# Extra full-array matmuls in the score steps of an attention and expert kernel

## The chip, the cores and the metric

The kernel runs on one core of one Trainium2 chip. The metric is the device time of one launch in microseconds (us). The engines of the core are PE (TensorE: matrix products from SBUF into the eight PSUM banks), DVE (VectorE), ACT (ScalarE), POOL (GpSimd) and SP (SyncE, which issues most DMAs). PE's array runs at one of two clocks, 1.2 GHz or 2.4 GHz; the profile shows which of the two was granted as 0.50 or 1.00 of full speed.

## The reference, cut to what matters

```
x = hidden_states                       # (8, 512, 256), fp16
x = x + layernorm(attn(layernorm(x)))   # 16 heads of 16, causal
x = x + layernorm(ffn(layernorm(x)))    # 8 experts, the top 2 of each token

attn: q = (x wq' + bq) / 4, k = x wk' + bk, v = x wv' + bv
      p = softmax(q k' + mask) over keys, in fp32;  out = (p v) wo' + bo
ffn:  logits = x Ws + bs, softmax over the 2 largest
      y_e = (silu(x Wg_e) * (x Wu_e)) Wd_e, summed with these two weights
```

## The kernel before, in words

The launch has three stages, one block each: attention (with routing and the preparation of the expert weights), experts, combine. The change lies in the attention stage alone.

Attention goes over 8 batch items b and, in each, over 4 groups g of 4 heads: 32 groups, `grp = 4 * b + g`. Each group is cut into 12 score steps, i = 0 to 11 (`NF`). In a step PE does two kinds of score matmuls, each over the 16 dimensions of one head, padded to 32 rows of the array:

- `scores_kq` (L938): the scores of this group with keys on the partitions, into one of two banks (`ST_BANK`). ACT takes their exponential into `pT` (L569), POOL zeroes the masked corner (L471), and `values` (L969) multiplies `pT` by v into `PV_BANK`: matmuls of 128 rows, but only 17 columns each.
- `scores_qk` (L929): the scores of the group two ahead, with queries on the partitions, into one of two other banks (`S_BANK`). DVE reduces each row to its maximum (L680), which `add_maxima` (L949, L952) later folds into q on PE.

The two kinds of a step use different rows of the array. Every group also projects q, k and v three groups ahead (`project_q` L905 in steps 1 and 2, `project_k` L912 in steps 3 and 4, `project_v` L921 in step 5), and `add_maxima` runs in steps 6 and 7. For b >= 1 a "chain" of the batch item before hangs on fixed steps: transposes of the attention output (group 0, steps 7 and 8), the output projection `project_out` (L979; group 1, steps 0 and 2), transposes of the normalised rows (group 2, step 11), `logits` (group 3, step 1) and `ranks` (group 3, step 8). The transposes of the next item's input stand in group 0, steps 10 and 11.

PE's queue is strictly in this written order. It goes on to a step when ACT has freed the score bank (`p_ready`) and DVE the other one (`s_max`):

```
for i in range(NF):
    pe.wait_ge(p_ready, NF * grp + i + 1)
    scores_kq(g, i)
    if ahead:
        pe.wait_ge(s_max, NF * (grp + 2) + i - 1)
        scores_qk((g + 2) % G, i)
```

So ACT and DVE may be up to two steps apart from PE. `Q_BANK`, `K_BANK` and `M_BANK` are shared by the projections and the chain; a table `USE` numbers the uses of each in order, `k_filled` and `m_filled` count the fills by PE, and `k_taken` and `m_taken` the reads by ACT or DVE. `K_BANK` holds in turn k (steps 3 and 4, taken by ACT after the exponential of step 5), half of the output projection, `logits` and `ranks`; `M_BANK` holds v (step 5, taken by DVE in step 7), transposes and the other half of the output projection.

After the last group there is a rest of the chain, without scores; then the experts stage, whose matmuls use all 128 rows, and combine, which has no matmul.

Of the kernel before, what the change touches and what calls it, by code (L numbers as in the profile page):

```python
# [18 lines left out]
G, J = 4, 4  # L19
# [121 lines left out]
def attention(nc, sb, sem, spare, bank, keep, x, wq, wk, wv, wo, bq, bk, bv, bo, ws, bs, wg, wu, wd,  # L141
# [3 lines left out]
    ident = keep["ident"]  # L145
    stack = ExitStack()
    with stack:
# [3 lines left out]
        wo_sb = sb(stack, "wo_sb", [P, KD, D], F16)  # L151
# [57 lines left out]
        PV_BANK, Q_BANK, K_BANK, M_BANK = bank[4], bank[5], bank[6], bank[7]  # L209
# [22 lines left out]
        k_filled, k_taken = sem("k_filled"), sem("k_taken")  # L232
        m_filled, m_taken = sem("m_filled"), sem("m_taken")
# [32 lines left out]
        AT_LOGITS, AT_RANKS = (3, 1), (3, 8)  # L266
        VALUES_AT = {8: (0, 1), 9: (2, 3), 10: (4, 5), 11: (6,)}
        LATE_AT = {0: (7,), 2: (8, 9), 3: (10, 11)}

        AT_TAKE_ATT, AT_TAKE_V = 4, 7  # L270
        AT_NEXT_NORM = ((0, 0), (0, 1), (0, 1), (0, 2), (0, 3), (0, 5), (0, 6))
# [6 lines left out]
        def uses_of():  # L278

            q, k, m = [], [], [("xnT", 0)]  # L280
            for g in range(G - 1):
                q.append(("q", g))
                k.append(("k", g))
                m.append(("v", g))
            q.append(("max", 0))
            for b in range(B + 1):
                for g in range(G):
                    grp, chain = G * b + g, b > 0
                    project = grp + 3 <= LAST
                    if chain and g == 1:  # L290
                        k.append(("y0", b - 1))
                        m.append(("y1", b - 1))
                    if chain and g == 3:
                        k.append(("logits", b - 1))
                    if project:
                        q.append(("q", grp + 3))
                        k.append(("k", grp + 3))
                        m.append(("v", grp + 3))
                    if grp + 1 <= LAST:
                        q.append(("max", grp + 1))  # L300
                    if chain and g == 0:
                        m.append(("attT", b - 1))
                    if g == 0 and b < B - 1:
                        m.append(("xnT", b + 1))
                    if chain and g == 2:
                        m.append(("xn2T", b - 1))
                    if chain and g == 3:
                        k.append(("ranks", b - 1))
            return {key: n for bank_uses in (q, k, m) for n, key in enumerate(bank_uses)}

        USE = uses_of()
# [29 lines left out]
        with nc.Block() as block:  # L341
# [547 lines left out]
            def _(pe):  # L889
                mm = nc.tensor.matmul  # L890
# [11 lines left out]
                def project_q(grp, k):  # L902
                    if k == 0:
                        pe.wait_ge(q_taken, USE["q", grp])
                    last = mm(Q_BANK[:, :], wq_sb[:, k, grp % G, :], xnT[:, k, :], start=(k == 0), stop=(k == KD - 1))  # L905
                    if k == KD - 1:
                        last.then_inc(q_filled, 1)
# [17 lines left out]
                def scores_qk(g, i):  # L925
                    (j, tiles), at = S_FILLS[i], 0
                    for qt in tiles:
                        n = P * (qt + 1)
                        last = mm(S_BANK[i % 2][:, at:at + n], qT[32 * j:32 * j + 32, g, P * qt:P * (qt + 1)],  # L929
                                  kT[32 * j:32 * j + 32, g, 0:n], start=True, stop=True)  # L930
                        at += n
                    last.then_inc(s_mm, 1)

                def scores_kq(g, i):
                    (j, tiles), at = FILLS[i], 0
                    for kt in tiles:
                        n = T - P * kt
                        last = mm(ST_BANK[i % 2][:, at:at + n], kT[32 * j:32 * j + 32, g, P * kt:P * (kt + 1)],  # L938
                                  qT[32 * j:32 * j + 32, g, P * kt:T], start=True, stop=True)
                        at += n  # L940
                    last.then_inc(st_mm, 1)

                def add_maxima(grp, half):

                    g = grp % G
                    if half == 0:
                        pe.wait_ge(s_max, NF * (grp + 1))
                        pe.wait_ge(q_taken, USE["max", grp])
                        mm(Q_BANK[:, :], ident[:, :], qT[:, g, :], start=True, stop=False)  # L949
                    else:  # L950
                        for t in range(QT):
                            last = mm(Q_BANK[:, P * t:P * (t + 1)], nmax[:, g % 2, t, :], ident[:, :],  # L952
                                      start=False, stop=(t == QT - 1))
                        last.then_inc(q_filled, 1)
# [37 lines left out]
                def ranks(b):  # L992
# [8 lines left out]
                        last = mm(TOTAL, ones[:, :], both[:, s, :], start=(s == 0), stop=(s == QT - 1))  # L1001
                    last.then_inc(k_filled, 1)

                def batch(b, first, in_last):
                    for g in range(G):
                        grp = G * b + g
                        ahead, project, chain = grp + 2 <= LAST, grp + 3 <= LAST, not first

                        pe.wait_ge(q_taken, USE["max", grp] + 1)
                        if ahead:  # L1010
                            pe.wait_ge(q_taken, USE["q", grp + 2] + 1)
                            pe.wait_ge(k_taken, USE["k", grp + 2] + 1)
# [6 lines that stand above are left out]
                            if grp:  # L1019
                                for n in LATE_AT.get(i, ()):  # L1020
                                    values(grp - 1, n)
                            for n in VALUES_AT.get(i, ()):
                                values(grp, n)
                            if project:
                                if i == AT_Q[0] and g == 1:
                                    pe.wait_ge(m_taken, USE["xnT", b + 1] + 1)
                                if i in AT_Q:
                                    project_q(grp + 3, AT_Q.index(i))
                                if i in AT_K:
                                    project_k(grp + 3, AT_K.index(i))  # L1030
                                if i == AT_V:
                                    project_v(grp + 3)
                            if i in AT_MAXIMA and grp < LAST:
                                add_maxima(grp + 1, AT_MAXIMA.index(i))
                            if chain:
                                if (g, i) == AT_ATT_T[0]:
                                    pe.wait_ge(att_out, grp)
                                if (g, i) in AT_ATT_T:
                                    transpose4(("attT", b - 1), att, (AT_ATT_T.index((g, i)),))
                                if (g, i) in AT_Y:  # L1040
                                    project_out(b - 1, AT_Y.index((g, i)))
                                if (g, i) == AT_XN2_T:
                                    pe.wait_ge(xn2_ready, b)
                                    transpose4(("xn2T", b - 1), xn2, range(KD))
                                if (g, i) == AT_LOGITS:
                                    logits(b - 1)
                                if (g, i) == AT_RANKS:
                                    ranks(b - 1)
                            if not in_last:
                                if (g, i) == AT_NEXT_T[0]:  # L1050
                                    pe.wait_ge(xn_ready, b + 2)
                                if (g, i) in AT_NEXT_T:
                                    transpose4(("xnT", b + 1), xn, (AT_NEXT_T.index((g, i)),))
# [26 lines left out]
                for b in range(B):  # L1080
                    batch(b, b == 0, b == B - 1)
                for at in sorted(LATE_AT):
                    for n in LATE_AT[at]:
                        values(LAST, n)
# [519 lines left out]
```

## Time and profile before

| what | us |
|---|---|
| median of 3 runs (lowest, highest) | 1024.5 (1023.63, 1026.18) |
| the profiled execution's own time | 1025.51 |
| its span, first to last instruction | 1023.8 |
| batch loop of attention (from the first step to the end of the last) | 36.6 to 527 |
| experts' matmuls | 573 to 958.5 |
| mean granted clock of PE over the span | 0.698 |

"Busy" counts a matmul to its modelled end, some 0.17 us after its last column has gone in, so that a busy PE is not PE at its peak. The distance between the starts of two matmuls that stand behind one another is the better measure of what one costs. In the rows below, L numbers are lines of the kernel; "xN" is a count; a time in brackets is how long the engine stood idle before, with what released it. Ahead of 19.1 us the record of the clock has no entry and the profile shows 1.00 there; the spacing of the matmuls is that of 1.2 GHz.

### The profile page before, as it was taken

The numbers are of one execution on the slowest core, as the hardware profiler recorded it, in microseconds if no ns is written. First come the engines' busy times: TensorE is split into PE (matmuls) and PEld (weight loads), VectorE is DVE, ScalarE is ACT, GpSimd is POOL, SyncE is SP. The second block draws the span as 40 slices with busy tenths as digits, with TensorE's granted clock in tenths as the row PEclk, the third lists the DMA queues.
The fourth block names the chain that finished last, engine by engine and source line by source line (L and its number), as shares of the span: only waits on it lengthen the run. The fifth ranks groups of instructions, "written<-read, shape, count | busy, mean of one in ns | idle before, by whom it ended". The sixth has DMA issues, their size and how long they took to land. (4 is left out here: it accounts for less than half of the span.)

```text
span 1023.8 us, 22660 instructions
## 1 busy us (share of the span) xinstructions
PE 835.0 (82%) x6684; PEld 479.6 (47%) x6685; DVE 683.5 (67%) x2640; ACT 554.0 (54%) x1006; POOL 368.4 (36%) x427
## 2 busy tenths in 40 slices
PE   3588787799999999999950599999999999999400
PEld 1122323233333333333330477787777787778300
DVE  5676798798888888888845255555555555555265
ACT  4588777656655655666530254455545445445144
POOL 3665655653425344351653112121121211212124
PEclk9555555555555555555555699999999999999755
DMA  5433322110100001010101411011111101101077
GB/s 154 129 119 105 105 93 84 46 35 14 40 2 27 27 22 33 6 38 1 43 19 40 135 49 46 31 46 31 46 44 33 46 31 46 46 31 42 20 250 242
DMA packets 52754, 61.45 MB, mean 60 GB/s; under 512 B 5264, under 2 KB 39696, under 8 KB 52688
## 3 DMA queue, kind: packets, MB, share of 16 engines
q1 hardware_dynamic: 46896, 46.14, 15.0%
q0 software_dynamic: 5792, 14.49, 4.0%
q8 instruction: 34, 0.56, 0.2%
q14 instruction: 32, 0.26, 0.1%
HBM read 37.71 MB, written 22.90 MB: 59 GB/s over the span
## 5 line engine op out<-in xcount | busy, mean ns | idle before, releaser
L569 ACT ACTIVATE pT<-bank 128x512 f16<-128x512 f32 (+1 forms) x384 | 200.6, 531 | 160.9 <-PE bank L938 159.2
L680 DVE CUSTOM_DVE_ANT_0 unused<-bank,mask 128x384 f16<-128x384 f32 (+3 forms) x512 | 234.4, 483 | 73.3 <-PE bank L929 71.4
L938 PE MATMUL bank<-qT,kT 32*128 32x384 f16 (+3 forms) x512 | 203.0, 449 | 23.3 <-ACT pT L569 23.2
L929 PE MATMUL bank<-kT,qT 32*128 32x384 f16 (+3 forms) x512 | 201.8, 448 | 16.1 <-DVE nmax L680 15.3
L1369 PE MATMUL bank<-xT,gu_part 128*128 128x256 f16 (+1 forms) x1716 | 202.0, 276 | 5.0 <-issue 4.1
L1217 POOL DMA_INDIRECT expert_rows<-y_sb,dest x78 | 74.9, 960 | 321.1 <-DVE y_sb L1329 309.2
L1369 PEld LDWEIGHTS bank<-xT,gu_part 128*128 (+1 forms) x1716 | 167.1, 101 | 40.0 <-issue 14.1
L1391 PE MATMUL bank<-wd_part,h 128*128 (+1 forms) x1404 | 171.8, 273 | 3.3 <-ACT h L1250 0.5
L1391 PEld LDWEIGHTS bank<-wd_part,h 128*128 128x128 f16 (+1 forms) x1404 | 126.1, 97 | 39.4 <-issue 17.8
L471 POOL TENSOR_SCALAR_AFFINE_SELECT pT<-pT 128x512 f16<-128x512 f16 x128 | 80.1, 637 | 155.1 <-ACT pT L569 154.6
L1310 DVE SCALAR_TENSOR_TENSOR hid<-bank,act_g 128x512 f32<-128x512 f32 (+2 forms) x156 | 86.7, 556 | 71.3 <-ACT act_g L1243 70.0
L1243 ACT ACTIVATE act_g<-bank 128x512 f32<-128x512 f32 (+2 forms) x156 | 71.1, 481 | 106.5 <-PE bank L1369 106.1
L1250 ACT ACTIVATE h<-hid 128x512 f16<-128x512 f32 (+2 forms) x156 | 81.6, 523 | 85.1 <-DVE hid L1310 77.6
L1316 DVE TENSOR_TENSOR h<-hid,h 128x512 f16<-128x512 f32 (+2 forms) x156 | 86.9, 557 | 58.0 <-ACT h L1250 49.7
L969 PEld LDWEIGHTS bank<-va,pT 128*128 128x128 f16 x1280 | 51.0, 106 | 98.3 <-issue 86.4
L938 PEld LDWEIGHTS bank<-qT,kT 32*128 32x128 f16 x512 | 41.1, 101 | 110.7 <-issue 59.2
L969 PE MATMUL bank<-va,pT 128*128 128x17 f16 x1280 | 71.5, 179 | 5.0 <-POOL pT L471 4.9
L135 POOL DMA_INDIRECT dispatch_rows<-rows,slot x64 | 63.8, 998 | 16.1 <-issue 16.1
L1329 DVE TENSOR_SCALAR y_sb<-bank,share 128x256 f32<-128x256 f32 x78 | 34.1, 479 | 49.0 <-PE bank L1391 49.0
L929 PEld LDWEIGHTS bank<-kT,qT 32*128 32x128 f16 x512 | 41.2, 102 | 44.5 <-DVE nmax L680 42.2
L458 POOL TENSOR_TENSOR gu_part<-stage,gu_part 128x1280 f16<-128x1280 f32 (+1 forms) x32 | 47.2, 1498 | 38.8 <-ACT stage L543 38.8
L680 DVE DVE_READ_ACCUMULATOR2_ANT nmax<- 128x1 f16 x512 | 42.8, 84 | 0.0
(148 smaller groups left out, 939.1 us busy)
## 6 DMA issues: line engine op xcount, KB each, us to landing
ys<-expert_rows SPq DMA_DIRECT2D x16, 512.0 KB, 4.7
stage<-wg SPq DMA_DIRECT2D x8, 688.0 KB, 4.0
stage<-wu SPq DMA_DIRECT2D x8, 688.0 KB, 4.1
stage<-wd SPq DMA_DIRECT2D x8, 640.0 KB, 4.3
xin<-dispatch_rows SPq DMA_DIRECT2D x39, 130.0 KB
out<-res SPq DMA_DIRECT2D x16, 256.0 KB, 3.3
x_sb<-x SPq DMA_DIRECT2D x8, 256.0 KB
xr_sb<-x SPq DMA_DIRECT2D x8, 256.0 KB, 3.3
```

The source lines that it names most:

```text
L471: last = gp.affine_select(out=diagonal, in_=diagonal, compare_op=ALU.is_ge, fill=0.0, base=0, pattern=[[0, J], [1, P]], channel_multiplier=-1)
L569: sc.activation(pT[:, lo:hi], ST_BANK[i % 2][:, 0:hi - lo], ACT.Exp, scale=1.0 / INV_SCALE).then_inc(p_ready, 1)
L680: last = v.tensor_tensor_reduce(out=unused[:, i % 2, at:at + n], in0=S_BANK[i % 2][:, at:at + n], in1=mask[:, T - n:T], scale=-1.0, scalar ...
L929: last = mm(S_BANK[i % 2][:, at:at + n], qT[32 * j:32 * j + 32, g, P * qt:P * (qt + 1)], kT[32 * j:32 * j + 32, g, 0:n], start=True, stop= ...
L938: last = mm(ST_BANK[i % 2][:, at:at + n], kT[32 * j:32 * j + 32, g, P * kt:P * (kt + 1)], qT[32 * j:32 * j + 32, g, P * kt:T], start=True, ...
L969: last = mm(OUT[:, qt, j, 0:HD + 1], pT[:, at:at + P], va[:, g, kt, j, :], start=(i == 0 and qt == 0), stop=(i == NF - 1 and qt == QT - 1))
L1217: gp.indirect_dma_start(out=ys_dram[:, :], in_=y_sb[j][:, t, :], in_offset=None, out_offset=bass.IndirectOffsetOnAxis(ap=dest[j][:, t:t + ...
L1250: sc.activation(h1[rows, c, cols], hid[rows, c, cols], ACT.Copy).then_inc(h1_ready, 1)
L1310: v.scalar_tensor_tensor(hid[rows, c, cols], other, HSCALE / WSCALE, act_g[rows, c, cols], ALU.mult, ALU.mult).then_inc(hid_ready, 1)
L1316: v.tensor_tensor(h2[rows, c, cols], hid[rows, c, cols], h1[rows, c, cols], ALU.subtract).then_inc(h2_ready, 1)
L1369: last = mm(dst[0:width, :], gu_part[part][:, bass.ds(col + (k * GU + at), width)], xT[j][:, k, :], start=(s == 0), stop=(s == 2 * KD - 1))
L1391: last = mm(Y_BANK[t][:, 0:D], h[0:rows, c // 2, at:at + P], wd_part[w][0:rows, bass.ds(col + c * D, D)], start=(c == 0 and s == 0), stop= ...
```

## The change

`AT_WARM_M, AT_WARM_K, WARM = 4, 7, 3` is added to the constants, and to PE's program a function that issues n matmuls of the full array: 128 rows by 128 columns of weights (`ident`) with 512 columns of `wo_sb` going through. Each overwrites the bank; nothing reads the result.

```diff
+                def keep_warm(target, n):
+                    for _ in range(n):
+                        mm(target[:, :], ident[:, :], wo_sb[:, :, :].rearrange("p k d -> p (k d)"),
+                           start=True, stop=True)
...
+                            if i == AT_WARM_M and g != 1:
+                                if project:
+                                    pe.wait_ge(m_taken, USE["v", grp + 3])
+                                keep_warm(M_BANK, WARM)
+                            if i == AT_WARM_K and project:
+                                pe.wait_ge(k_taken, USE["k", grp + 3] + 1)
+                            if i == AT_WARM_K and not project and g:
+                                pe.wait_ge(k_taken, USE[("y0" if g < G - 1 else "logits"), b - 1] + 1)
+                            if i >= AT_WARM_K and not (chain and g == 3 and i > AT_WARM_K):
+                                keep_warm(K_BANK, WARM)
+                            if i == AT_WARM_K + 2 and chain and g == 3:
+                                pe.wait_ge(m_taken, USE["v", grp + 3] + 1 if project else USE["xn2T", b - 1] + 1)
+                            if i >= AT_WARM_K + 2 and chain and g == 3:
+                                keep_warm(M_BANK, WARM)
+                            if i == 0 and g == 0 and b > 1:
+                                pe.wait_ge(k_taken, USE["ranks", b - 2] + 1)
+                            if i == 0 and (g != 1 or not chain):
+                                keep_warm(K_BANK, WARM)
```

The lines stand in PE's step loop after `add_maxima` and ahead of the chain's work. They act in steps 0, 4 and 7 to 11. Left out are step 0 of group 1 in the chain, step 4 of group 1, and step 8 of group 3 in the chain, where the bank is in use. No instruction is removed or moved on any engine.

## Rows read from the trace of the kernel before

**Rows 1.** The page: the span in 40 slices, busy tenths and granted clock.
```profile
PE   3588787799999999999950599999999999999400
DVE  5676798798888888888845255555555555555265
PEclk9555555555555555555555699999999999999755
```

**Rows 2.** Busy time by stretch: batch items 0, 1, 2, 4, 7.
```profile
core 0: us, PE busy (x) PEld busy (x) DVE busy (x) ACT busy (x) POOL busy (x), PEclk, DMA share, GB/s
36.64:106.67 70.03, 50.96 (x353) 17.43 (x354) 47.53 (x187) 56.10 (x87) 42.04 (x36) 0.50 0.39 119
106.67:177.96 71.29, 56.18 (x430) 21.45 (x428) 60.76 (x246) 53.34 (x88) 40.39 (x39) 0.50 0.29 89
177.96:242.88 64.92, 57.26 (x430) 22.05 (x428) 55.28 (x256) 39.71 (x71) 32.87 (x38) 0.50 0.11 35
...
301.57:360.26 58.69, 56.39 (x430) 21.98 (x428) 50.51 (x256) 34.97 (x66) 24.91 (x33) 0.50 0.08 24
...
477.94:527.00 49.06, 43.86 (x352) 17.87 (x349) 34.09 (x169) 29.69 (x58) 23.18 (x31) 0.50 0.08 23
```

**Rows 3.** Timeline of PE from 17 us: start, length, line, shapes, count.
```profile
17.11 1.06 PE L912 MATMUL bank<-xnT,wk_sb 128*128 128x512 f16 x2
17.97 0.63 PE L921 MATMUL bank<-wv_sb,xnT 128*128 128x64 f16 x8
...
19.19 0.60 PE L912 MATMUL bank<-xnT,wk_sb 128*128 128x512 f16 x2
19.62 0.40 PE L921 MATMUL bank<-wv_sb,xnT 128*128 128x64 f16 x8
20.14 0.39 PE L929 MATMUL bank<-kT,qT 32*128 32x384 f16 x4
```

**Rows 4.** Busy time by 1 us, where the granted clock changes.
```profile
22.00:23.00 1.00, 0.69 (x4) 0.11 (x2) 1.00 (x8) 0.98 (x1) 0.00 (x0) 0.77 0.04 8
578.00:579.00 1.00, 1.00 (x7) 0.73 (x6) 0.19 (x1) 0.60 (x1) 0.00 (x0) 0.55 1.05 289
961.00:962.00 1.00, 0.00 (x0) 0.00 (x0) 0.00 (x0) 0.00 (x0) 0.69 (x2) 0.60 0.26 94
```

**Rows 5.** Timeline of PE where the experts begin.
```profile
574.55 7.09 PE L1369 MATMUL bank<-xT,gu_part 128*128 128x256 f16 x44 [0.77 <-ACT xT L1236]
```

**Rows 6.** Timeline of PE, group 22: step 1 and the scores of step 2.
```profile
391.81 0.60 PE L938 MATMUL bank<-qT,kT 32*128 32x512 f16 x1
391.81 0.60 PE L929 MATMUL bank<-kT,qT 32*128 32x384 f16 x2
392.35 0.61 PE L905 MATMUL bank<-xnT,wq_sb 128*128 128x512 f16 x1
392.88 0.60 PE L938 MATMUL bank<-qT,kT 32*128 32x512 f16 x1
```

**Rows 7.** Timeline around group 20: ranks taken, k taken, second half of the maxima.
```profile
301.23 0.16 DVE L795 TENSOR_TENSOR fill<-fill,bank 128x8 f32<-128x8 f32 x1
...
309.00 0.68 ACT L526 ACTIVATE kT<-bank,bk_sb 128x512 f16<-128x512 f32 x1
...
310.55 0.61 PE L952 MATMUL bank<-ident,nmax 128*128 128x128 f16 x4
```

**Rows 8.** Waits, longest in total: who for whom, us, times, longest.
```profile
ACT pT L569 <- PE bank L938: 159.2, 231, 4.2
DVE unused L680 <- PE bank L929: 71.4, 102, 5.3
```

**Rows 9.** Busy time in group 22: steps 1 to 6, then 7 to the next 0.
```profile
391.81:398.48 6.67, 6.67 (x43) 1.94 (x40) 6.52 (x32) 4.70 (x9) 2.48 (x3) 0.50 0.36 99
398.48:406.11 7.63, 7.14 (x59) 3.22 (x58) 6.79 (x32) 2.87 (x8) 4.15 (x6) 0.50 0.01 2
```

More of the change, by code:

```diff
@@ L268, in attention @@
         LATE_AT = {0: (7,), 2: (8, 9), 3: (10, 11)}
+        AT_WARM_M, AT_WARM_K, WARM = 4, 7, 3
         AT_TAKE_ATT, AT_TAKE_V = 4, 7
```

## The prediction

> **What bounds the kernel now.** I read the page's forty slices first. The reader sees two stages with a busy PE and two different clocks: PE is at 9 tenths from about slice 9 to 20 with the clock at 5, and at 9 tenths again in the experts, slices 23 to 38, with the clock at 9 (full) [rows 1]. The change touches the first of the two only, so I took busy time by batch item next. Items 3 to 6 take 58.7 us each, PE busy for 56.4, DVE for 50.5, ACT for 35.0, all at 0.50, that is 1.2 GHz; items 0 to 2 take 65 to 71 us with PE busy 51 to 57, and item 7 takes 49.1 [rows 2]. So from item 3 on PE is the bound and DVE stands 8.2 us behind it; in items 0 to 2 PE waits for 19.1, 15.1 and 7.7 us.
>
> What the two clocks are worth is in the only stretch of this stage that saw both: two matmuls of 512 columns are 0.86 us from start to start of the next work at 17.11, and 0.43 at 19.19, so 0.43 against 0.215 each [rows 3]. What PE did before each change of clock: it ran projections of 128 rows back to back, here from 17.1 us on, and at 19.19 they go at the higher rate; from 20.14 came score matmuls of 32 rows with waits between, and it was back at 1.2 GHz at about 22.5 [rows 3, 4]. It rose once more at 578.9, after 4.4 us of expert matmuls of 128 rows without a gap, and fell at 961.2, after the last matmul [rows 4, 5]. In between, 500 us of attention, it never rose, though projections, transposes and values use 128 rows. One step shows what it ran: the two kinds of scores start together and last 0.54 us to the next matmul, 0.43 of them for 512 columns and 0.11 for the passage from 32 rows to 128; a projection follows with 0.43 + 0.10 [rows 6]. For half of this step at most two groups of 32 rows are at work.
>
> **The change part by part.** It removes nothing. By its conditions it adds 27 blocks of three in item 0 (81 matmuls) and 25 in each of items 1 to 7 (75), 606 in all.
>
> *The added matmuls, if the clock stays as it is.* Each costs 0.43 us [rows 3], as they follow one another without a passage; nearly every block stands behind work of 128 rows in the same step (a projection, maxima or values), so that no new passage arises either. 75 x 0.43 = 32.2 us for an item, 606 x 0.43 = 260 us in all. PE's queue is the bound, so what hides them is only PE's idle time: 19.1 + 15.1 + 7.7 + 4 x 2.3 + 5.2 = 56 us [rows 2]. The blocks stand at fixed places and meet perhaps half of it, 28 us. Sum: +232 (204 to 260).
>
> *If the clock rises and stays.* The added ones cost 75 x 0.215 = 16.1 us for an item [rows 3]. What they give back is PE's own columns: 48 score pairs of 512, 16 projection matmuls of 512, 32 of 64 for v, 4 x 1024 for the maxima, 24 transposes of 128 and 8 x 256 for the output projection, 44,000 columns, or 86 times 512; 86 x 0.215 = 18.5 us. Values (17 columns) and the passages of 0.1 us are charged as before. Net, PE has 2.4 us less of an item's 58.7, and that is the small end of the gain. The large end is DVE's 50.5 us busy, 8.2 less [rows 2]. Between them, the steps differ: 18 of group 22's 21 added matmuls lie in steps 7 to 0, 3.9 us at 0.215, where PE was busy for 7.14 of 7.63 us and gets about 1.9 back (six score pairs, 512 columns of maxima, 1024 of transposes): 8 to 9 us, longer than now. Steps 1 to 6 get 2.5 back for 0.65 and are then DVE's, 6.52 of 6.67 busy, less what PE can run ahead, two steps [rows 9]. 8.5 + 5 to 6 is 13.5 to 14.5 for the 14.3 of now. I take 1 us for a group, 4 for an item, nearer the PE row than the DVE row. Six items (1 to 6) give 24; item 0, with 81 added for as many columns given back, nothing, as does item 7, which has nearly no projections to speed up. Sum: about -25 (-14 to -57).
>
> *The added waits.* All stand on PE; what is queued behind each is the next step's scores, for which ACT and DVE wait: they already wait for scores for 159 and 71 us [rows 8]. k is read by ACT until 309.68 and the maxima of step 7, ahead of the new wait, go out at 310.55, 0.9 us later; the read of the ranks ends at 301.39 and the step that waits for it starts its scores only at 301.57, where item 4 begins [rows 2, 7]. The wait for v in step 4 asks for what the projection of step 5 asks for already. Nothing, and 0.5 us for a group (16 us) if PE at twice the clock reaches them sooner than ACT does.
>
> *DVE, ACT, POOL and the DMA queues* get no instruction. With a faster PE, DVE is the next late one in steps 1 to 6.
>
> [...] PE was busy for 56.4 of 58.7 us in each item and the clock stayed at 0.50 [rows 2]. [...] So being busy as the profile counts it is not enough, and whether three matmuls of the full array between scores are, no row shows.
>
> **The rivals.**
>
> A. *The clock rises and mostly stays.* For it: it rose both times after nothing but 128-row matmuls [rows 3, 5], and the change puts 1.3 us of them (at 0.43 each) into seven of twelve steps. Against: steps 1, 2, 3, 5 and 6, and 0 to 6 in group 1, stay nearly as they were, and like scores with waits let the clock fall within 2.7 us of the last projection [rows 3, 4]. Time: 1025.5 - 25 = 1000.5 for the profiled execution, 1.0 us less for the median, 999.5; with its bounds 968 to 1012.
>
> B. *It rises and falls in every group.* An item's PE time goes up by 34.6 us (the 16.1 and 18.5 a second time) times the share s of PE's columns that still runs at 1.2 GHz; against the gain of 4 the two balance at s = 0.12, which is how little A can lose. At s = 0.25 an item is 4.7 us longer, at 0.5 13.3; times 8 that is +38 to +106, less 15 for idle time in items 0 to 2: about 1050 to 1115, and around no change for a small s. For it: the uneven steps, the fall at 22.5. Against: in the experts the clock holds over all their own short waits [rows 1].
>
> C. *It never rises*: the change doesn't do what it says. The matmuls are then nothing but PE work in PE's own queue: 1025.5 + 232 - 1 = 1256 (1228 to 1285). It is the case on the other side; it decides from the first group on, and PE's clock would stand at 5 through attention as now. For it: 500 us with up to two projections in a row and no rise, and between two blocks of three there always are scores and two passages. Against: with the blocks, 128-row work becomes the larger part of PE's time in steps 7 to 0.
>
> **How the numbers follow.** A 0.40, B 0.27, C 0.33. Nothing in the rows lies between "scores with projections", which didn't raise the clock, and "projections alone", which did, so the three are near to one another; A is the likeliest by a little, and its time, rounded, is my forecast: 1000 us. A's own range is 975 to 1015. Both signs hold much of the chance, so the range has to reach into C: from 975 to 1262 it leaves out little of A's low end, all above 1262 of C (some 0.13) and no part of B. A run of this kernel is told from no change at about 0.3% (3 us). Faster: A but for its weak end, 0.37, and B at a small share, 0.03; same: 0.03 from each, 0.06; slower: C 0.33 and B 0.21, 0.54.
>
> **What would show it.** The clock row of the page in slices 3 to 20: 9 for A, a mixture for B, 5 for C. The added matmuls, a group of 606 in the costliest groups, start 0.215 us apart under A and 0.43 under C. Items 3 to 6 come at 54 to 56 us for A and near 90 for C. DVE's busy 50.5 of an item must not change. PE waiting on ACT's read of k or DVE's read of v at the new lines would show the waits mis-priced. The forecast is wrong if the clock rises but falls at steps 1 to 6 of most groups, or if items 3 to 6 run at full clock and still take 58 us, because DVE and PE no longer overlap.

## The result, and the profile after

The changed kernel takes 1068.0 us (median of 4 runs, 1062.9 to 1075.9), the kernel before 1025.2 in the same comparison: a ratio of 1.043, 95% interval 1.036 to 1.049. It is slower. The forecast of 1000 us was that of case A; what came is case B, the clock that rises and falls. The ratios leave out runs that lie over 1.5% above the fastest of the same kernel, and the medians keep them: one with two matmuls in a block (1116.9), two with 13 in a group (1070.0 and 1072.3) and one with 7 in step 7 of group 0 (1033.8).

The page's slices, answering to [rows 1]. The reader is to see a clock row in slices 3 to 20 that goes between 6 and 9: in most slices it is up for one stretch and down for another.

```profile
PE   3698988999998999999994089999999999999500
DVE  5667688798778788777854445555555555555366
PEclk9579687689889888988975589999999999999855
```

The busy times of items 0, 1, 2, 4, 6 and 7, cut at the same steps as [rows 2]; the columns are the same. Every item is longer: 75.0 for 70.0, 78.5 for 71.3, 66.1 for 64.9, 61.9 for 58.7 and 64.9 for 59.0. Item 7 is cut here at the start of its last step in both kernels, and takes 56.0 for 47.7; the last line is that of before. Items 3 and 5, not shown, take 66.1 and 63.1 for 58.7. DVE's time stays within 2 us of what it was. PE's is up by only 0.7 us in item 4 and 3.5 in item 6, since most of its columns go at the double rate (the clock is at 0.92 and 0.87).

```profile
35.98:110.98 75.00, 60.76 (x435) 20.74 (x435) 48.35 (x188) 56.84 (x87) 44.70 (x37) 0.76 0.35 111
110.98:189.50 78.52, 69.16 (x503) 25.29 (x503) 61.58 (x253) 54.05 (x87) 41.02 (x40) 0.71 0.28 83
189.50:255.62 66.12, 60.99 (x502) 24.06 (x502) 53.40 (x251) 39.28 (x70) 31.21 (x36) 0.83 0.10 32
...
321.68:383.56 61.88, 57.11 (x502) 23.36 (x501) 50.74 (x255) 33.86 (x65) 25.32 (x34) 0.92 0.08 23
...
446.65:511.56 64.91, 60.02 (x503) 23.94 (x503) 50.84 (x255) 33.97 (x65) 25.27 (x34) 0.87 0.06 18
511.56:567.56 56.00, 52.85 (x413) 19.92 (x412) 33.94 (x166) 28.93 (x56) 22.31 (x30) 0.78 0.07 20
```
```profile
477.94:525.66 47.72, 43.16 (x344) 17.49 (x341) 33.43 (x164) 29.19 (x57) 22.71 (x30) 0.50 0.08 23
```

One fall and one rise, from the timeline of PE in group 17 (item 4, group 1, which has no block in steps 0 to 6). The clock falls at 345.1. The reader is to see what came before: steps with one piece of 128-row work each beside the scores (here the first half of the maxima in step 6), and in step 7 a wait of 1.05 us. The first block, at 345.90, then takes 1.42 us to the next scores, 3 x 0.43 and the passage; the third, at 350.25, starts at 1.2 GHz as well, and the next at 352.29 takes 0.74.

```profile
343.43 0.39 PE L951 MATMUL bank<-qT,ident 128*128 128x512 f16 x1
343.75 0.39 PE L940 MATMUL bank<-qT,kT 32*128 32x384 f16 x2
345.19 0.39 PE L931 MATMUL bank<-kT,qT 32*128 32x256 f16 x1 [1.05 <-issue]
...
345.90 1.49 PE L1008 MATMUL bank<-wo_sb,ident 128*128 128x512 f16 x3
347.32 0.39 PE L940 MATMUL bank<-qT,kT 32*128 32x256 f16 x1
...
352.29 0.81 PE L1008 MATMUL bank<-wo_sb,ident 128*128 128x512 f16 x3
353.03 0.28 PE L940 MATMUL bank<-qT,kT 32*128 32x256 f16 x1
```

The same by 1 us (PE's busy time is the figure behind the comma, the granted clock the third from the end): PE is busy for 1.00 of most microseconds but for 0.13 only of the one ahead of the fall, where the wait stands; the clock goes from 1.00 to 0.50 and is back at 351.9, after three blocks.

```profile
343.00:344.00 1.00, 1.00 (x12) 0.36 (x8) 0.85 (x8) 1.00 (x3) 0.69 (x2) 1.00 0.00 0
344.00:345.00 1.00, 0.13 (x2) 0.00 (x0) 1.00 (x5) 0.90 (x2) 1.00 (x1) 1.00 0.21 67
345.00:346.00 1.00, 0.81 (x6) 0.60 (x7) 1.00 (x5) 0.00 (x0) 0.99 (x3) 0.55 0.23 75
348.00:349.00 1.00, 1.00 (x11) 0.35 (x9) 1.00 (x7) 0.62 (x2) 0.92 (x2) 0.50 0.00 0
351.00:352.00 1.00, 1.00 (x4) 0.10 (x2) 0.21 (x2) 0.00 (x0) 0.00 (x0) 0.53 0.00 0
352.00:353.00 1.00, 1.00 (x13) 0.41 (x11) 0.70 (x2) 0.39 (x1) 0.00 (x0) 1.00 0.00 0
```

Between 36 and 566 us the clock falls 23 times, and 22 of the falls are in steps 4 to 8 of a group (15 in step 7 or 8), so during or right behind the steps that got little or nothing; group 1 has one in every item. Each rise is in one of steps 8 to 0. Counted over all matmuls of that stretch by the clock at their start, 26% of PE's columns went at 1.2 GHz, and 36% of the added matmuls.

Some groups of the changed kernel run at full clock from end to end. Groups 0 and 3 of item 4, and below them the same two before: 16.24 for 15.80 and 13.46 for 13.57. So a held clock gives nothing here either, where I had forecast 1 us for a group.

```profile
321.68:337.92 16.24, 14.19 (x128) 6.14 (x128) 12.98 (x65) 8.54 (x16) 7.02 (x10) 1.00 0.09 26
370.10:383.56 13.46, 13.08 (x147) 5.76 (x145) 11.17 (x67) 9.29 (x18) 2.27 (x4) 1.00 0.00 1
```
```profile
301.57:317.37 15.80, 14.81 (x109) 5.85 (x107) 13.41 (x67) 8.84 (x17) 7.12 (x10) 0.50 0.09 27
346.69:360.26 13.57, 13.26 (x129) 5.42 (x129) 10.79 (x65) 9.41 (x18) 1.86 (x3) 0.50 0.00 1
```

### The profile page after: what moved, and what is told of

Read it like the earlier page. It is cut to its first block and busy times, and to the rows that moved or that the text cites. A ratio compares the mean times of both kernels' runs of the same rounds, so it can differ in the third digit from the quotient of the medians.

```text
span 1064.8 us, 23872 instructions
## 1 busy us (share of the span) xinstructions
PE 882.8 (83%) x7290; PEld 499.4 (47%) x7291; DVE 685.2 (64%) x2640; ACT 550.5 (52%) x1006; POOL 371.3 (35%) x427
## 5 line engine op out<-in xcount | busy, mean ns | idle before, releaser
L571 ACT ACTIVATE pT<-bank 128x512 f16<-128x512 f32 (+1 forms) x384 | 197.9, 530 | 204.7 <-PE bank L940 199.7
L1008 PE MATMUL bank<-wo_sb,ident 128*128 128x512 f16 x606 | 210.0, 466 | 0.0
L931 PE MATMUL bank<-kT,qT 32*128 32x384 f16 (+3 forms) x512 | 150.2, 336 | 23.7 <-DVE nmax L682 17.0
L940 PE MATMUL bank<-qT,kT 32*128 32x128 f16 (+3 forms) x512 | 145.0, 329 | 20.9 <-ACT pT L571 20.8
L940 PEld LDWEIGHTS bank<-qT,kT 32*128 32x128 f16 x512 | 37.6, 93 | 155.6 <-issue 91.3
L971 PEld LDWEIGHTS bank<-va,pT 128*128 128x128 f16 x1280 | 48.1, 99 | 60.1 <-issue 58.6
L1008 PEld LDWEIGHTS bank<-wo_sb,ident 128*128 128x128 f16 x606 | 52.7, 107 | 40.0 <-issue 22.1
L971 PE MATMUL bank<-va,pT 128*128 128x17 f16 x1280 | 68.8, 175 | 0.7 <-POOL pT L473 0.7
```

The lines of the kernel that those rows point to most:

```text
L571: sc.activation(pT[:, lo:hi], ST_BANK[i % 2][:, 0:hi - lo], ACT.Exp, scale=1.0 / INV_SCALE).then_inc(p_ready, 1)
L971: last = mm(OUT[:, qt, j, 0:HD + 1], pT[:, at:at + P], va[:, g, kt, j, :], start=(i == 0 and qt == 0), stop=(i == NF - 1 and qt == QT - 1))
L1008: mm(target[:, :], ident[:, :], wo_sb[:, :, :].rearrange("p k d -> p (k d)"), start=True, stop=True)
```

## The experiments

My theory after the result had two parts. First, the clock answers to how much of the array works, so it rises in the blocks of steps 7 to 0 and falls in steps 1 to 6 and in group 1, which got nothing; what still runs at 1.2 GHz pays 0.43 us for each added matmul. Second, even where the clock holds, three matmuls in a step make PE the bound in steps 8 to 0, so little is won. Rivals: the added waits cost it; the added work costs in proportion, whatever the clock; the falls alone cost it, and a held clock would give the 4 us of an item that I had forecast.

**The waits alone.**

```diff
-        AT_WARM_M, AT_WARM_K, WARM = 4, 7, 3
+        AT_WARM_M, AT_WARM_K, WARM = 4, 7, 0
```

> The changed kernel with no added matmul in a block (0 in place of 3): the added waits alone are left. My theory (the loss is time of PE's columns, dear where the clock has fallen, and the waits are nothing): 1025, within 3 us of before, clock row 5 through attention. Rival (the added waits hold PE's queue back): 1040 or more, with PE idle at the new lines.

1023.4 against 1023.2, ratio 0.9998 (0.9987 to 1.0008). The waits cost nothing at 1.2 GHz. In the changed kernel's own profile no idle time of PE stands ahead of the added matmuls, at either clock; that rival is out.

**The same matmuls over 32 rows.** The output is not used by anything here either; only the rows that work are fewer.

```diff
-                        mm(target[:, :], ident[:, :], wo_sb[:, :, :].rearrange("p k d -> p (k d)"),
+                        mm(target[:, :], ident[0:32, :], wo_sb[0:32, :, :].rearrange("p k d -> p (k d)"),
```

> The same 606 matmuls in the same places, with 32 rows of the array instead of 128 (same columns, same banks, same waits). My theory (the clock answers to how much of the array works, so these do not lift it): clock 0.50 through attention, each 0.43 us, 1165 to 1255; the low end if the next scores, on other rows, start beside the last of a block. Rival (PE merely being busy lifts the clock): as the changed kernel, mean clock 0.85 and about 1068.

1179.0, ratio 1.152 (1.149 to 1.154). The clock row of its page stands at 5 through attention, as before, though PE is busier than in the changed kernel (all of item 4's 80.14 us); the mean clock is 0.673, for 0.850 there. Places, columns and waits are the same, so it shows that the rows at work, not the busy time of PE, lift the clock; whether it is the rows as such or the data in them was not separated. It comes close to case C, but at +156 us for the 204 to 260 that I had worked out there. The timeline of its PE shows why, at the start of group 18: scores on other rows start 0.01 us behind the first matmul of a block (412.47 and 412.48) and ahead of its other two (412.87). So PE's written order did not hold between matmuls on different rows: at 410.46 the `scores_qk` of step 0 (L931) start ahead of its `scores_kq` (L940, 411.70), which is written before them, and of the last two of the block before (L1008, 410.85).

```profile
PEclk9555555555555555555555555999999999999955
410.46 0.60 PE L931 MATMUL bank<-kT,qT 32*128 32x384 f16 x2
410.85 1.06 PE L1008 MATMUL bank<-wo_sb,ident 32*128 32x512 f16 x2
411.70 0.63 PE L940 MATMUL bank<-qT,kT 32*128 32x512 f16 x1
...
412.47 0.60 PE L1008 MATMUL bank<-wo_sb,ident 32*128 32x512 f16 x1
412.48 0.60 PE L940 MATMUL bank<-qT,kT 32*128 32x512 f16 x1
412.49 0.60 PE L931 MATMUL bank<-kT,qT 32*128 32x384 f16 x2
412.87 1.06 PE L1008 MATMUL bank<-wo_sb,ident 32*128 32x512 f16 x2
```

**Two, four and one in a block** (2, 4 and 1 in place of 3 in the same line).

> The changed kernel with two matmuls in a block instead of three (404 in all). My theory (what counts is when the clock rises and falls; with less full-array work between two scores it comes up more seldom, and every cold stretch pays 0.43 for each): slower than the changed kernel in spite of a third less work, 1100 to 1180, mean clock under 0.80. Rival (the loss is in proportion to the added work): 1025 + 43 x 2/3 = 1054, mean clock about as in the changed kernel.

> The changed kernel with four matmuls in a block (808). My theory (the clock falls in steps 1 to 6 and in group 1, where nothing is added, so a fourth does not keep it up; each costs PE 0.215 us where held and 0.43 where not): 1080 to 1110, mean clock 0.84 to 0.88. Rival (more full-array work simply holds the clock better and three was too few): mean clock 0.93 or more and 1060 or less.

> The changed kernel with one matmul in a block (202). My theory: the clock hardly ever comes up, mean clock 0.70 to 0.72; 202 x 0.43 = 87 us less about 19 for idle time: 1085 to 1100. Rival (loss in proportion to the added work): 1023 + 43 / 3 = 1037.

| in a block | added | us | ratio (interval) | mean clock |
|---|---|---|---|---|
| 0 | 0 | 1023.4 | 0.9998 (0.9987 to 1.0008) | 0.698 |
| 1 | 202 | 1060.5 | 1.034 (1.032 to 1.036) | 0.694 |
| 2 | 404 | 1102.6 | 1.077 (1.072 to 1.081) | 0.735 |
| 3 | 606 | 1068.0 | 1.043 (1.036 to 1.049) | 0.850 |
| 4 | 808 | 1078.4 | 1.050 (1.048 to 1.053) | 0.882 |

The mean clock is that of the profiled execution, from its first to its last instruction. The kernel before has 0.698 as well: 1.00 up to 22.5 us (with an entry from 19.1 on only), 0.50 to 578.9, 1.00 to 961.2 and 0.50 behind that.

The loss is not in proportion to the work: it grows by 37 and 42 us with one and two, where the clock stays down or comes up in a few groups only (with two, 88% of the added matmuls still start at 1.2 GHz), drops by 35 with the third, where it comes up in every group, and grows again. The page's clock rows of the kernels with two and with four, in this order:

```profile
PEclk9565566655655686655655569999999999999855
```
```profile
PEclk9589888889899998988985579999999999999855
```

With one, I had 1085 to 1100; it is 1060. More is hidden than I had counted: an item's 25 added matmuls are 10.7 us at 0.43, and item 4 goes from 58.7 to 63.7 us. So 5.7 us of them found room where [rows 2] shows 2.3 us of PE not busy; that the trace lists a matmul for longer than it holds up the next one (at 19.19 two of them for 0.60 us, and what follows them starts after 0.43, so 0.17 [rows 3]) may be the reason, but was not tested. In that item PE is busy for 63.73 of 63.75 us, and the clock stays at 0.50. With four, 1078 just missed my 1080 from below, and the clock is not held.

**Spread over the steps.** 1 in each of steps 1 to 6 (in `M_BANK`, in steps 5 and 6 in `Q_BANK`, none where no bank is free), 3 in step 7, 2 in steps 8 to 0.

```diff
-        AT_WARM_M, AT_WARM_K, WARM = 4, 7, 3
+        WARM = (2, 1, 1, 1, 1, 1, 1, 3, 2, 2, 2, 2)
...
+                            if n and i in (1, 2, 3, 4):
+                                if chain and g == 1:
+                                    if i < 3:
+                                        pe.wait_ge(m_taken, USE["y1", b - 1])
+                                        keep_warm(M_BANK, n)
...
+                                elif project:
+                                    pe.wait_ge(m_taken, USE["v", grp + 3])
+                                    keep_warm(M_BANK, n)
+                            if n and i == 5 and grp < LAST:
+                                pe.wait_ge(q_taken, USE["max", grp + 1])
+                                keep_warm(Q_BANK, n)
```

> The added matmuls spread over all twelve steps where a bank is free: 1 in each of steps 1 to 6, 3 in step 7, 2 in each of steps 8 to 11 and 0 (19 in a group instead of 21). My theory (the clock fell in steps 1 to 6, which had nothing added, and the blocks of three in steps 8 to 0 held PE where DVE had little to do): the clock holds through most of items 3 to 6, which come at 53 to 57 us, total 995 to 1020, faster than before. Rival 1 (added work costs what it costs wherever it stands): about 1060. Rival 2 (with two in a row it does not come up): 1150 or more.

1046.4, ratio 1.023 (1.021 to 1.025): a miss on the total. Items 3 to 6 take 57.8, 57.7, 56.7 and 56.6 us, of which two lie in my 53 to 57. Its page and its items 0, 1 and 5: the clock row stays at 9 from slice 12 to 20, and an item at full clock takes 56.7 us, 2 less than before. In items 0 and 1 the clock is down for much of the time (0.67 and 0.57), and they cost 9 us each; PE waits there for ACT's `pT`, nine times and 11.8 us in all, but what lets the clock fall in them was not tried by itself.

```profile
PEclk9577565889899999999955599999999999999755
35.80:114.59 78.79, 67.08 (x430) 19.37 (x430) 49.11 (x188) 56.62 (x87) 44.65 (x37) 0.67 0.34 106
114.59:194.91 80.32, 77.46 (x497) 24.19 (x497) 61.03 (x244) 54.45 (x87) 38.26 (x37) 0.57 0.26 81
374.95:431.64 56.69, 52.54 (x498) 20.87 (x498) 50.49 (x255) 34.20 (x65) 24.78 (x34) 1.00 0.09 25
```

**The blocks of three, and one more in the empty steps.** This separates the falls from the work: it adds to the changed kernel and takes away only the blocks of step 4 in the last two groups.

```diff
+        WARM = (3, 1, 1, 1, 3, 1, 1, 3, 3, 3, 3, 3)
```

> The changed kernel's blocks of three stay, and one more matmul stands in each of steps 1, 2, 3, 5 and 6 where a bank is free (up to 26 in a group, in all items). My theory (the clock fell because these steps had nothing added; but blocks of three in steps 8 to 0 make PE the bound there even at full clock): the clock holds through items 3 to 6, mean clock 0.90 or more, and yet these items take 59 to 62 us, more than the 58.7 of before; total 1045 to 1065. Rival (what is lost is lost by the falling clock alone): items 3 to 6 at 55 us or less, total under 1025.

1040.1, ratio 1.016 (1.014 to 1.018), mean clock 0.911, with 749 added matmuls for 606. More work, in the steps where the clock fell, takes 27 us off the 43. The total is below my 1045 to 1065 and above the rival's 1025. Its items 3 and 4 run at full clock from end to end and take 58.1 us; I had said 59 to 62, the rival 55 or less. Below them steps 1 to 6 and 7 to 0 of its group 18, to be set beside the same steps of group 22 in [rows 9]: 5.81 for 6.67, and 8.65 for 7.63.

```profile
PEclk9589898999999999999975599999999999999855
249.29:307.38 58.09, 55.64 (x523) 22.68 (x522) 50.59 (x255) 34.18 (x65) 24.83 (x34) 1.00 0.09 25
307.38:365.46 58.08, 55.63 (x521) 22.67 (x522) 50.57 (x255) 34.18 (x65) 24.83 (x34) 1.00 0.08 24
338.17:343.98 5.81, 5.81 (x48) 1.95 (x48) 5.67 (x29) 4.17 (x8) 1.93 (x3) 1.00 0.40 110
343.98:352.63 8.65, 8.20 (x77) 3.51 (x77) 7.71 (x36) 3.74 (x9) 4.15 (x6) 1.00 0.02 5
```

**In items 3 to 6 only.** Blocks of three and ones in item 3's first group lift the clock; after it 13 in a group (1 in steps 8 to 0, below), or 19 (the numbers of the spread version in place of `LIGHT`).

```diff
+        LIGHT = (1, 1, 0, 1, 1, 1, 1, 3, 1, 1, 1, 1)
+        LIFT = (3, 1, 1, 1, 3, 1, 1, 3, 3, 3, 3, 3)
...
+                def added(b, g, i):
+                    if not 3 <= b <= 6:
+                        return 0
+                    return (LIFT if (b, g) == (3, 0) else LIGHT)[i]
```

> Matmuls added in items 3 to 6 only, where PE has no idle time for the clock to fall in: in item 3's first group blocks of three to lift the clock, then 1 in nearly every step (13 in a group, 3 of them in step 7). My theory (spread so, the clock holds; with one instead of two or three in steps 8 to 11 PE is no longer the bound there): items 3 to 6 at 54 to 56 us, total 1004 to 1015, faster than before. Rival 1 (with so few the clock falls in the first item and stays down): 1040 to 1090. Rival 2 (held or not, DVE and the hand-over of banks set the pace): items at 57 to 58.7, 1018 to 1024.

> As the spread version (19 in a group, 2 in each of steps 8 to 0), in items 3 to 6 only, with the same lift in item 3's first group. My theory: the clock holds as it did there in items 3 to 6, items at 56.5 to 57.5 us, total 1012 to 1019; the 23 us that the spread version lost came from items 0 to 2 and 7. Rival (the lift is luck, the clock falls): 1040 or more.

With 13 it fails: 1062.6 median (1048 to 1072), ratio 1.024 (1.021 to 1.028). In the profiled run, the longest of the five, the clock comes up after the lift and once an item later, but does not stay, and item 5 takes 71.6 us, with PE busy throughout; the other four runs have mean clocks of 0.71 to 0.74. With 19 it mostly holds, with one fall in group 0 of item 5 and one in that of item 6, which take 57.8 and 58.1 us: 1021.3, ratio 0.996 (0.994 to 0.997), 2 us above my 1012 to 1019. The page's clock row and item 5 of the first; then of the second the clock row, the first group of item 3, which lifts the clock and costs 4.9 us more than the 15.8 us of such a group, and item 4.

```profile
PEclk9555555557755555555555589999999999999855
378.86:450.44 71.58, 71.58 (x476) 23.68 (x476) 53.16 (x255) 35.40 (x65) 24.84 (x33) 0.52 0.07 19
```
```profile
PEclk9555555555999989898555699999999999999855
241.16:261.88 20.72, 20.72 (x135) 7.16 (x133) 14.41 (x68) 8.84 (x17) 7.44 (x10) 0.63 0.07 20
302.60:359.38 56.78, 52.54 (x497) 20.87 (x497) 50.52 (x255) 34.17 (x65) 24.84 (x34) 1.00 0.09 25
```

Two attempts to keep it up, in place of the 19: with `LAST_G` in group 3 and 7 in step 7 of group 0, then with `FIRST_G` in group 0.

```diff
+        LAST_G = (1, 1, 1, 1, 1, 1, 1, 3, 1, 1, 1, 1)
+        FIRST_G = (2, 1, 1, 2, 3, 2, 2, 7, 2, 2, 2, 2)
```

> As the version with 19 in a group in items 3 to 6 (1021), with 1 instead of 2 in steps 8 to 0 of group 3, where PE is the bound and DVE has 11.2 of 13.4 us to do, and 7 in step 7 of group 0, where PE waits 1 us for DVE and the clock fell. My theory: group 3 comes at 12.3 to 12.8 us, the clock does not fall in group 0, which stays at 16.1: total 1013 to 1018. Rival 1 (with 1 in a step the clock falls in group 3): 1030 or more. Rival 2 (DVE sets the pace of a whole item, so that what group 3 gains is lost in the next group 0): 1019 to 1022.

> As the version with 19 in a group in items 3 to 6 (1021), with more in the first group of an item, where its two falls of the clock began: 2 instead of 1 in steps 3, 5 and 6, 3 in step 4, 7 in step 7, where PE waits for DVE. My theory (a held clock is worth about 2 us of an item's 58.7, and no more, since DVE sets the pace of steps 1 to 7): no fall from the lift in item 3 to item 7, items 4 to 6 at 56.5 to 57.2 us, total 1017 to 1021, runs closer together than the version with less in group 3. Rival (PE's clock is worth the 4 us of an item that I had forecast, and the falls alone hid it): items at 55 us or less, total 1014 or less.

The first is 1023.7, with runs from 1014.8 to 1033.8 (ratio 0.998, 0.995 to 1.000): no difference clear of the noise, and outside my range and both rivals'. In the profiled run group 3 did take 12.7 to 12.9 us, and item 4, at full clock, 55.9, the shortest of all; but the clock fell in item 3's group 2, at the end of item 4 and in item 5's group 1. The second is 1018.3, ratio 0.992 (0.991 to 0.994), runs within 3 us of one another: 0.8% faster than the kernel before. Its clock is not held without a fall, as I had said: it drops once in item 3 and once in item 6, which takes 57.7 us. Its page, and its items 4 and 5 at 56.4 us, 2.3 less than before; the 55 us of the rival is not reached.

```profile
PEclk9555555555999999998555799999999999999755
301.10:357.45 56.35, 53.65 (x506) 21.62 (x506) 50.73 (x255) 34.25 (x65) 24.74 (x34) 1.00 0.09 25
357.45:413.81 56.36, 53.66 (x507) 21.63 (x507) 50.75 (x255) 34.25 (x65) 24.75 (x34) 1.00 0.09 25
```

## Why the prediction was wrong, point by point

- *What bounds the kernel.* PE, as said; but its idle time was read from a busy share in which a matmul is listed for some 0.17 us longer than it holds up the next (0.60 us for 0.43 at 19.19 [rows 3]). An item has about 5.7 us of room for added matmuls and not 2.3, if each costs 0.43, as the kernel with one in a block shows.
- *The price, 0.43 or 0.215 us.* Right: 1.42 us with the passage for three at 345.90, where the granted clock is 0.50, and 0.74 at 352.29, where it is 1.00. 512 columns in 0.43 us are 1.19 a ns and in 0.215 us 2.38, which is what I call 1.2 and 2.4 GHz.
- *The waits at nothing.* Right, measured by themselves at 1.2 GHz, and without idle time of PE at the added lines in the changed kernel. The group at 301 to 311 us in [rows 7] is 16, not 20.
- *The choice of A.* This is the step that failed: "The clock rises and mostly stays". It rises in the blocks and falls 23 times, during or right behind steps 1 to 6 and in every group 1, as I had it against A. What came is B, which I gave 0.27, and 1068 lies in its 1050 to 1115. Against B I had set that the experts hold the clock over their waits [rows 1], and they do: in the kernel before it is 1.00 from 578.9 to 958.5 us, with PE busy for 372.05 of 379.60 and no wait over 0.5. But what stands around those waits is 128-row work, and around these it is scores. That the stated range holds 1068 is due to its width, as it reaches over B into C; the sign was wrong.
- *The gain of 4 us an item under a held clock.* Mis-sized: it is 0.6 with blocks of three and one more in the empty steps, 58.1 us, and the changed kernel's own groups at full clock show no more (16.24 for 15.80, 13.46 for 13.57). By parts, steps 7 to 0 came out as worked out (8.65 for "8 to 9") and steps 1 to 6 too (5.81 for "5 to 6", with five more matmuls, some 1.1 us); their sum of 14.46 is no gain on 14.30, and the 1 us that I took for a group is more than the 0.8 of the better end of that sum. (The -57 counts DVE's 8.2 us for seven items, though six were to gain.) So A's own time was out of reach even with the clock held. With fewer matmuls in steps 8 to 0 an item at full clock gains 1.9 to 2.8. Both signs that I had named for a wrong forecast came: the falls, and items at full clock that still take 58 us.
- *B's formula.* With s = 0.26 from the trace, 34.6 x 0.26 = 9.0 us an item; less the 4 it gives 1025 + 8 x 5.0 - 15 = 1050, less the measured 0.6 instead 1077; 1068 was measured.
- *Busy or idle.* Right that being busy is not enough: the matmuls over 32 rows keep PE busier than the changed kernel's do (80.14 of 80.14 us in item 4, for 57.11 of 61.88) and leave the clock at 0.50. Idle time of PE does not decide it here either. At 345.1 a wait of 1.05 us stands ahead of the fall; but with 13 in a group the clock is at 0.52 in an item in which PE is busy for 71.58 of 71.58 us, and with 19 spread over the steps it is at 1.00 where PE is busy for 52.54 of 56.69. That PE has next to no idle time in items 3 to 6, for which I had chosen them, did not keep the clock up with 13.

Where the 43 us went: some 27 at least to the falls, by the kernel with 27 us less and more work. In items 3 to 6, where its clock holds but for one fall, that kernel takes 1.6 us less than before in all, and the changed kernel 20.9 more: there the falls account for the whole loss. The other 16 stand mostly in items 0, 1 and 7: in that kernel's profiled run, at 1034.3 us the shortest of its five, they take 73.0, 74.9 and, to the last step, 53.6 us for 70.0, 71.3 and 47.7. Its clock is not held there (0.84, 0.89 and 0.89), so how much of this is the work itself stays open. What decides the moments of the falls from run to run (the spread of 13 us in the changed kernel's runs) was not tried.

## What to carry to other kernels

Matmuls that use few rows can keep PE busy and the clock low (here 32 rows, 80.14 of 80.14 us at 0.50). Extra full-array matmuls can lift it (here 606, a mean of 0.850 for 0.698), but here they paid only where no stretch of a few steps was left without them and the steps bound by PE got few, and only in the items in which PE hardly waits (2.3 us of 58.7 before): 0.8% at best. Price them at both clocks (0.43 and 0.215 us here) and ask first what the next engine leaves: here DVE's 50.5 us of 58.7 allowed 8.2 us at most, and 2 to 3 came. Too few of them is worse than none: with two in a block 88% of the added ones start at 1.2 GHz, and the launch is 79 us longer.

## What the runs showed of the hardware that I had not expected

The clock was at 0.52 in an item in which PE was busy throughout (71.58 us, 13 in a group) and at 1.00 in one in which PE stood idle for 4.1 of 56.7 us (19, spread); with 606 more matmuls of 32 rows it never rose in attention. A third matmul in a block made the launch 35 us shorter than two. By the starts in the trace, matmuls of 32 rows went ahead of others that are written before them and use other rows (410.46 ahead of 411.70 in the kernel with 32 rows).
